# Perceiver layer: the last batch's jobs in another order, and low halves of weights at the end of VectorE's steps

**Profile.** How to read it: one execution, slowest core, us unless ns; L and a number is a source line. 1 busy time by engine, 2 the same in 40 slices (tenths; PEclk the granted TensorE clock), 3 DMA queues, 4 the chain that set the end, 5 groups by cost and what they waited for, 6 DMA issues and landing times.

```text
span 763.9 us, 17972 instructions
## 1 busy us (share of the span) xinstructions
PE 715.6 (94%) x7468; PEld 540.5 (71%) x7468; DVE 562.3 (74%) x897; ACT 478.0 (63%) x727; POOL 322.5 (42%) x117
## 2 busy tenths in 40 slices
PE   4999999999999999999999999789788579999998
PEld 2677888888888888888888888677654446644443
DVE  7457877878878887877878778588887785874542
ACT  5456878878886886897788788666655523121220
POOL 2306635834844664575376367344334341200000
PEclk9999999999999999999999999999997879999999
DMA  8532473364336237434534733644431020102211
GB/s 323 150 85 57 88 234 72 73 192 102 83 83 213 67 82 221 97 73 106 167 82 99 223 94 74 182 120 110 124 89 56 20 102 3 56 1 101 75 44 55
DMA packets 40701, 81.70 MB, mean 107 GB/s; under 512 B 21544, under 2 KB 21672, under 8 KB 38832
## 3 DMA queue, kind: packets, MB, share of 16 engines
q1 hardware_dynamic: 40624, 80.61, 38.4%
HBM read 38.33 MB, written 1.05 MB: 52 GB/s over the span
## 4 chain that ended last, share of the span: by engine, by line
PE 81%; DVE 9%; ACT 3%; issue 3%; SPq 2%; DMA 2%; POOL 1%; ACTq 0%; DVEq 0%; POOLq 0%
PE banks L325 63%; PE banks L1073 6%; PE banks L1093 6%; DVE probs L1357 2%; PE banks L1108 2%; SPq L348 1%; PE banks L533 1%; DVE tile_mx L1345 1%; PE banks L1081 1%; DMA kv_mem<-in_wq 1%; ACT pp L1233 1%; PE banks L1086 1%; DMA kv_mem<-kst 1%; PE banks L516 1%; PE banks L454 1%
## 5 line engine op out<-in xcount | busy, mean ns | idle before, releaser
L1007 POOL TENSOR_TENSOR pp<-probs,pp 124x1664 f16<-124x1664 f32 x64 | 214.2, 3347 | 280.1 <-ACT pp L1233 280.1
L325 PE MATMUL banks<-wkv_hi,ctx_hi 128*124 128x256 f16 (+1 forms) x624 | 173.2, 278 | 0.5 <-DVE kv_mem L1338 0.5
L325 PE MATMUL banks<-wkv_hi,ctx_lo 128*124 128x256 f16 (+1 forms) x624 | 171.6, 275 | 0.0
L325 PE MATMUL banks<-wkv_lo,ctx_hi 128*124 128x256 f16 (+1 forms) x624 | 171.6, 275 | 0.0
L1345 DVE TENSOR_REDUCE tile_mx<-banks 124x128 f32<-124x1664 f32 x64 | 121.0, 1891 | 45.7 <-PE banks L1073 45.7
L325 PE MATMUL banks<-ctx_hi,wkv_hi 128*128 128x403 f16 x384 | 129.5, 337 | 0.0
L325 PE MATMUL banks<-ctx_hi,wkv_lo 128*128 128x403 f16 x384 | 129.1, 336 | 0.0
L325 PE MATMUL banks<-ctx_lo,wkv_hi 128*128 128x403 f16 x384 | 129.0, 336 | 0.0
L1237 ACT ACTIVATE probs<-probs 124x1664 f32<-124x1664 f32 x64 | 101.8, 1591 | 36.8 <-DVE probs L1357 36.7
L1357 DVE TENSOR_TENSOR probs<-banks,mx_row 124x1664 f32<-124x1664 f32 x64 | 120.3, 1879 | 2.9 <-ACT mx_row L1224 2.3
L1233 ACT CAST pp<-probs 124x1664 f16<-124x1664 f32 x64 | 101.0, 1577 | 0.1
(11 more groups left out here) (157 smaller groups left out, 1052.9 us busy)
## 6 DMA issues: line engine op xcount, KB each, us to landing
ctx_raw<-in_ctxt SPq DMA_DIRECT2D x24, 806.0 KB, 6.4
kv_mem<-kst SPq DMA_DIRECT2D x192, 100.8 KB, 2.2
kv_mem<-zt_hi SPq DMA_DIRECT2D x128, 100.8 KB, 2.2
ctx_raw<-in_we SPq DMA_DIRECT2D x8, 1024.0 KB, 4.8
kv_mem<-zt_lo SPq DMA_DIRECT2D x64, 100.8 KB, 2.2
q<-q_all SPq DMA_DIRECT2D x96, 16.0 KB, 1.9
xs<-in_x SPq DMA_DIRECT2D x4, 256.0 KB, 4.2
kv_mem<-in_wq SPq DMA_DIRECT2D x1, 1024.0 KB, 6.7
```

The lines of the kernel that those rows point to most:

```text
L325: mm = nc.tensor.matmul(dst, (lh, ll)[a], (rh, rl)[b], start=first and i == 0, stop=last and i == n - 1)
L1007: nc.gpsimd.tensor_tensor(p_lo, pair_of(n), p_hi, ALU.subtract).then_inc(p_lo_ok, 1)
```

**Starting point.**

| | before |
|---|---|
| median of 3 runs, us | 765.64 |
| the profiled execution, us | 766.09 |
| span of its trace, us | 763.9 |
| granted TensorE clock, mean of the span | 0.971 |
| TensorE (PE) busy | 715.6 us, 94% |
| VectorE (DVE) busy | 562.3 us, 74% |
| ScalarE (ACT) busy | 478.0 us, 63% |
| GpSimd (POOL) busy | 322.5 us, 42% |

**Computes.**

```python
x = x + xattn(layernorm(x), ctx_768)   # 8 batches, 64 queries, 1601 keys, 16 heads of 32, softmax
x = x + linear_attn(layernorm(x))      # elu(t) + 1 features: K^T V per batch, then Q (K^T V) / (Q sum K)
x = x + moe(layernorm(x))              # 8 experts of 512x512, top 2 by a gate
```

**Modification.**

- The last batch's jobs are dealt to other steps: ot, wo and zt beside the fillers of steps 0, 1 and 3, the keys, values and queries of the second layer in steps 4 to 7. The transpose of a maximum may run between the matmuls of such a job.
- VectorE treats the last two banks of every step after the next step's maxima, in the last batch too (in the other steps it did so before), and makes the low half of a weight at the end of its step; before, that stood between the first job of the step and the subtraction of the maximum.
- The first of the two weight loads of batch 6, step 3, moves to step 2. Bias rows are loaded and added in batch 1 instead of batch 6.
- The split of the gate's weights goes from VectorE to GpSimd, GpSimd's split of the fifth weight and ScalarE's high half of the seventh wait for features of the second layer; the minimum of a feature is taken later than its linear part, and normalised rows of tiles 0 and 1 and two of the value tiles lie elsewhere in memory.

Changed lines of the main hunks (arguments that pass the transpose into a job, and places in memory, are left out):

```diff
@@ -255,8 +256,9 @@
-        FINAL = {3: [("ot", 0), ("ot", 1)] + fillers(3) + [("wo", 0)], 4: [("wo", 1), ("zt", 0)],
-                 5: [("kk", 0), ("zt", 1), ("vv", 0)], 6: [("kk", 1), ("vv", 1)], 7: [("q2", 0), ("q2", 1)]}
+        FINAL = {0: fillers(0) + [("ot", 0), ("ot", 1)], 1: fillers(1) + [("wo", 0), ("wo", 1)],
+                 3: fillers(3) + [("zt", 0), ("zt", 1)], 4: [("kk", 0), ("vv", 0)], 5: [("kk", 1), ("vv", 1)],
+                 6: [("q2", 0)], 7: [("q2", 1)]}
@@ -270,14 +272,9 @@
-            if len(jobs) == 2:
-                return jobs[:1] + [TURN] + jobs[1:] + [ROW, pv, EXP]
-            if len(jobs) == 3:
-                return jobs[:1] + [TURN] + jobs[1:2] + [ROW] + jobs[2:] + [EXP, pv]
-            if len(jobs) == 4:
-                return jobs[:1] + [TURN] + jobs[1:2] + [ROW] + jobs[2:3] + [EXP] + jobs[3:] + [pv]
-            at = 3
-            return jobs[:at] + [TURN] + jobs[at:at + 1] + [ROW] + jobs[at + 1:at + 2] + [pv, EXP] + jobs[at + 2:]
+            if len(jobs) <= 2:
+                return jobs[:1] + [TURN, ROW] + jobs[1:] + [EXP, pv]
+            return jobs[:1] + [TURN] + jobs[1:2] + [ROW] + jobs[2:3] + [EXP] + jobs[3:] + [pv]
@@ -373,7 +370,7 @@
-        LOADS = {(B - 2, 3): (0, 1), (B - 2, 6): (2,), (B - 1, 0): (3,), (B - 1, 2): (4,), (B - 1, 5): (5,)}
+        LOADS = {(B - 2, 2): (0,), (B - 2, 3): (1,), (B - 2, 6): (2,), (B - 1, 0): (3,), (B - 1, 2): (4,), (B - 1, 5): (5,)}
@@ -437,6 +434,13 @@
+            pool.wait_ge(wg_in, 16)
+            nc.gpsimd.tensor_scalar(wg_raw, wg_raw, WS, None, ALU.mult).then_inc(wg_ok, 1)
+            pool.wait_ge(wg_ok, 1)
+            nc.gpsimd.tensor_scalar(wg_hl[:, 0], wg_raw, 1.0, None, ALU.mult).then_inc(wg_ok, 1)
+            pool.wait_ge(wg_ok, 2)
+            nc.gpsimd.tensor_tensor(wg_hl[:, 1], wg_raw, wg_hl[:, 0], ALU.subtract).then_inc(wg_ok, 1)
+            pool.wait_ge(phi_ok, 4)
@@ -656,6 +661,8 @@
+            act.wait_ge(phi_ok, 8)
+            act.wait_ge(kv_full, 4)
@@ -726,17 +733,15 @@
-                dve.wait_ge(ring_free, done)
-                minimum(i)
-                dve.wait_ge(ring_free, done)
-                minimum(2 + i)
+            dve.wait_ge(ring_free, after_final(("q2", 1)))
+            minimum(3)
@@ -982,11 +987,13 @@
-            for i in range(B - 2):
+            batch(0)
+            load_rows(sp)
+            for i in range(1, B - 2):
+                if i == 3:
+                    load_key_row(sp)
-            load_rows(sp)
-            load_key_row(sp)
@@ -1023,16 +1030,15 @@
-                    if final and g == 4:
+                    if final and g == 2:
+                        norm_rstd(pool, TT)
-                    if wb == B - 2 and 3 <= g < 3 + TT:
+                    if i == 1 and 3 <= g < 3 + TT:
-                    if final and g == 3:
-                        norm_rstd(pool, TT)
@@ -1304,17 +1308,16 @@
-                        if m == 1 and i + g > 0:
+                        if m == (1 if g < 6 or not final else 0) and i + g > 0:
-                        if final and m == 0 and g >= 4:
-                            if g == 5:
-                                scale_stage(act, SPLIT)
-                            elif g == 7:
-                                scaled_hi(act, SPLIT)
-                    for m in {5: [0], 6: [1], 7: [2, 3]}.get(g, ()) if final else ():
-                        feature_exp(act, m)
+                        if final and m == 1 and g == 5:
+                            scale_stage(act, SPLIT)
+                        if final and g == NP - 1 and m == 0:
+                            scaled_hi(act, SPLIT)
+                    if final and g >= 4:
+                        feature_exp(act, g - 4)
@@ -1367,13 +1370,28 @@
-        def finish_step(dve, i, g):
-            use, high = i * PER_B + PRE + 5 * g + 3, i * PER_B_HI + PRE + 4 * g + 3
-            dve.wait_ge(hi_ok, high + 1)
-            lo_job(fillers(g)[3], use % RING).then_inc(ring_free, 1)
-            dve.wait_ge(ring_full, use + 2)
-            pair_out(dve, i, g, ring[:, (use + 1) % RING, :])
+        def ring_use(dve, i, g, at_job):
+            final = i == B - 1
+            uses = [job for step in range(g) for job in order_of(step, final)] + order_of(g, final)[:at_job]
+            n = i * PER_B + PRE + len(uses)
+            h = i * PER_B_HI + PRE + sum(job[0] in WITH_HI for job in uses)
+            job = order_of(g, final)[at_job]
+            if job[0] in WITH_HI:
+                dve.wait_ge(hi_ok, h + 1)
+                lo_job(job, n % RING).then_inc(ring_free, 1)
+                return
+            dve.wait_ge(ring_full, n + 1)
+            if job[0] == "pv":
+                pair_out(dve, i, g, ring[:, n % RING, :])
+            else:
+                final_job_vector(dve, job, n % RING)
+        def kept_back(i, g):
+            if i == B - 1 and g >= NP - 2:
+                return 1 if g == NP - 2 else 0
+            return 2
@@ -1415,57 +1433,42 @@
-            def batch(i, par, final, wb=None):
-                n0, h0 = i * PER_B + PRE, i * PER_B_HI + PRE
-                n = h = 0
+            def batch(i, final, wb=None):
+                    last = final and g == NP - 1
+                    order = order_of(g, final)
+                    here = len(order) - kept_back(i, g)
+                    if not last:
+                        tile_maxima(dve, i * NP + (g + 2))
-                        norm_rows(dve, g - 4, TT + g - 4)
-                    if not (final and g == NP - 1):
-                        tile_maxima(dve, i * NP + (g + 2))
+                        nc.vector.memset(v_aug[g - 4][:, :, P:P + 1], 1.0).then_inc(ones_ok, 1)
+                    if not last:
+                        pair_max(dve, i * NP + (g + 2))
+                    if i + g > 0:
+                        before, step = i - (g == 0), (g - 1) % NP
+                        uses = len(order_of(step, before == B - 1))
+                        for at_job in range(uses - kept_back(before, step), uses):
+                            ring_use(dve, before, step, at_job)
+                    ring_use(dve, i, g, 0)
+                    if not last:
+                        less_max(dve, i * NP + (g + 2))
+                    if final and 4 <= g < NP - 1:
+                        dve.wait_ge(ring_free, after_final(order[0]))
+                        minimum(g - 4)
+                    for at_job in range(1, here):
+                        ring_use(dve, i, g, at_job)
+                    if (wb, g) in WSTEPS:
+                        weight_lo_part(dve, *WSTEPS[wb, g])
+                    if final and g == 2:
+                        for t in range(2):
+                            norm_rows(dve, t, TT + t, phi_k)
-                        nc.vector.memset(v_aug[g - 5][:, :, P:P + 1], 1.0).then_inc(ones_ok, 1)
-                    m, order = -1, order_of(g, final)
-                    uses = [job for job in plan_of(g, final) if job != EXP]
-                    turn_at = uses.index(TURN) - 1 if TURN in uses else None
-                    row_at = uses.index(ROW) - 2 if ROW in uses else None
-                    whole = final and g >= 2
-                    for at_job, job in enumerate(order if whole else order[:3]):
-                        if at_job == turn_at:
-                            pair_max(dve, i * NP + (g + 2))
-                        if at_job == row_at:
-                            less_max(dve, i * NP + (g + 2))
-                        if at_job == 0 and i + g > 0 and not (final and g > 2):
-                            finish_step(dve, i - (g == 0), (g - 1) % NP)
-                            n, h = n + 2 * (g > 0), h + (g > 0)
-                        if job[0] == "pv":
-                            dve.wait_ge(ring_full, n0 + (n + 1))
-                            pair_out(dve, i, job[1], ring[:, n % RING, :])
-                            n += 1
-                            continue
-                        m += 1
-                        if job[0] in WITH_HI:
-                            dve.wait_ge(hi_ok, h0 + (h + 1))
-                            lo_job(job, n % RING).then_inc(ring_free, 1)
-                            h += 1
-                        else:
-                            dve.wait_ge(ring_full, n0 + (n + 1))
-                            final_job_vector(dve, job, n % RING)
-                        n += 1
-                        if m == 0 and final and g >= 6:
-                            feature(dve, g - 6, phi_k[:, g - 6, :])
-                        if m == 0 and (wb, g) in WSTEPS:
-                            weight_lo_part(dve, *WSTEPS[wb, g])
-                    if final and g == 3:
-                        dve.wait_ge(wg_in, 16)
-                        nc.vector.tensor_scalar(wg_hl[:, 0], wg_raw, WS, None, ALU.mult).then_inc(wg_ok, 1)
-                        dve.wait_ge(wg_ok, 1)
```

(56 more changed lines are left out.)

**After the run.** Run time went down by 2.8%.

| | before | after |
|---|---|---|
| median, us | 765.95 (765.30 to 766.33, 4 runs) | 744.75 (744.13 to 746.42, 4 runs) |
| ratio of the times | | 0.972 (95% interval 0.9698 to 0.9742) |
| the profiled execution, us | 766.09 | 745.31 |
| span of its trace, us | 763.9 | 743.5 |
| granted TensorE clock, mean of the span | 0.971 | 0.982 |

The account below looks back on a forecast made before the run. TensorE was taken to bound steady steps, with time to be had between 480 and 650 us. Gains of 6.5 + 2 + 3 + 5 = 16.5 us gave 749 us, 8 times in 10 between 741 and 758.

Parts of the forecast that it names:

- The bound: TensorE alone sets the time from 320 to 400 us; the time to be had lies between 480 and 650 us.
- The low halves, 6 to 7 us: Seven steps become bound by VectorE at 8.7 us; 6 to 7 of TensorE's 10.1 us wait for the subtraction saved.
- The weight load, 2 us: Keys wait 2.8 us behind two weight loads; starting one load a step earlier saves 2 us.
- GpSimd's later weight work, 3 us: At the last batch's end TensorE waits 5.3 us for the last outputs; GpSimd's weight work after them saves 3 us.
- Moving ot and wo (transposes and output projection) into full steps costs what it saves: In the last batch, moving wo and ot into full steps costs about what it saves later.
- Clock, 5 us: With fewer TensorE pauses, 5 of the 10.7 us lost to the clock come back.
- The way it could end slower: Low halves delay the next maximum by 2.3 us, GpSimd holds the tail's normalisation 8 us: about 768 us; slower 0.04.

**Why the prediction was right, and where its steps were not.**

**The main cause of the measured outcome** is the place of the low halves of the weights (a weight minus its float16 high half) in VectorE's step. Moved to the end of the step alone, in the kernel before, they gave 10.3 of the 21.2 us, the largest part; put back alone in the changed kernel they cost 10.2. Before, the low half stood just ahead of the subtraction of the maximum, for which the next scores on TensorE wait, and four of the eight low halves were held up besides while GpSimd worked: 2.3 us for 1.2 us of work. One step whose low half was not held up was 9.9 us long all the same, instead of 7.9: TensorE paused for 1.8 us, and behind the pause 21 matmuls took 4.2 us instead of 2.5, at a granted clock of 0.83 over the step instead of 1.00. The other gains are 4 to 5.6 us from the earlier weight load (with the bias rows) and some 7 us from the new order of the last batch, its later GpSimd work included; what in that order gives them was not taken apart further.

The prediction was 749 us, as a sum of 16.5 us of gain; 744.75 was measured, a gain of 21.2. That the sum came so near is in part luck: three of its terms were too small (the low halves, the weight load, and the new order, put at nothing), and one, the clock, was counted for itself though the others hold it.

- *The bound.* That the time to be had lay in the two last batches, where TensorE pauses and loses clock, and that steady steps stay as they are: held. Idle time ahead of the tail fell by 15.3 us and busy time by 6.0, with the same number of matmuls.
- *The low halves, 6 to 7 us.* The direction was right, the size too small: 10.3 us. The step that failed is that 2.3 us are VectorE's work, and that seven steps become bound by VectorE at 8.7 us. The 2.3 us, read from two of the eight low halves, held about 1.2 us of waiting for GpSimd; at the step's end the low half took 1.21 us, and four of the steps were 7.9 us long, as long as a steady one. Nor do 6 to 7 us follow from the prediction's own figures: seven steps that are 0.7 us longer leave 5.2 of the 10.1 us.
- *The weight load, 2 us.* Too small: putting the loads and bias rows back cost 5.6 us, adding them to the moved low halves gave 4.1. The wait for the keys was counted but not what comes behind it: with the loads put back, after a wait of 3.2 us, the next 47 matmuls took 5.8 us at half the clock instead of 3.4. Nor was the wait for the weight itself: in the kernel before, ScalarE waits 4.0 us in step 4 of batch 6 for the weight that it splits, VectorE 3.8 us behind it and TensorE 1.0; with the load a step earlier ScalarE does not wait for it.
- *GpSimd's later weight work, 3 us.* With that alone the kernel before gained 2.7 us, so the mechanism and the size held. In the changed kernel, though, starting GpSimd early again lengthened nothing up to the tail, since the minimum of the last feature, which GpSimd holds up, now comes behind the last outputs: there that order is what does it.
- *Moving ot and wo (transposes and output projection) into full steps costs what it saves.* This missed. Against the kernel with the low halves, loads and bias rows changed alone, which took 751.79 us, the new order gave 7.0 us: by the traces steps 0 to 3 grew by 7.0 and the steps behind them fell by 13.6, of which some 2.7 may lie in the execution that was traced, which was slower than its median. In the stage behind step 3 TensorE had been idle for 13.9 of 50.5 us in the kernel before and ran at 0.86, and is idle for 6.3 of 35.7 and at 0.95 now, so the jobs that left it took more time away than they brought to the full steps. In the old order GpSimd's later start alone gave 2.7 us.
- *Clock, 5 us.* 6.0 us of busy time came back, all of it ahead of the tail: partly in the steps of the low halves and behind the wait for the keys, so that it stands in the lines on these as well. The tail, at 0.95 before and after, gave back nothing (154.99 and 155.29 us).
- *The way it could end slower* (low halves delay the next maximum, GpSimd holds up the tail) did not come about: most steps with a low half in batch 6 were 7.9 us long, and the tail kept its length.

**What to carry to other kernels.**

Work that nobody waits for in this step belongs behind the instruction that the next step waits for, even where the engine has time for it: here two microseconds in each of four steps and 10.3 in all, on an engine that was busy for three quarters of the time. When an instruction takes 1.2 us in one place and 2.3 in another, look at what the neighbour engine runs at that moment before you take the longer time for its work. And count a pause of TensorE together with the slower matmuls behind it: with the weight loads put back, TensorE paused for 2.4 us more, and the trace lost 4.9 us.

**What the runs showed that was not expected.**

- How sharply VectorE waits for GpSimd: a minimum of 0.40 us took 3.45, and a feature of 0.68 us took 4.55, while GpSimd's instruction ran. The feature has two inputs in SBUF; the minimum has one, with its output in SBUF too, and why it was held up is not shown. An instruction whose inputs are a bank and one tile in SBUF was not: a low half of values from a bank took its usual 0.7 us at 526.64 us of the kernel before, within GpSimd's instruction of 525.12 to 528.46. The Trainium skill (SBUF — State Buffer, Who interferes with whom) has VectorE with at most one SBUF input, outside its two-port modes, free of GpSimd; for this instruction the trace agrees.
- How much a little more waiting takes. Behind the wait for the keys the same 47 matmuls took 3.4 us in the changed kernel (wait of 1.6 us), 5.1 with the low halves put back (1.9 us) and with low halves, loads and rows changed in the old order (2.2 us), 5.1 in the kernel before (2.8 us), and 5.8 with the loads put back (3.2 us). In the first the granted clock from 490 to 495 us was 1.00, in the last 0.50. Shorter pauses for other reasons lie near some of these waits, so the lengths alone do not order the clock.
